# Attention and routed FFN on one core: FFN products moved ahead of the output projection, weights and bias rows widened to the whole array, tie ranks taken from a masked score row

### Which function is being tuned?

```python
q  = x @ Wq + bq
kv = (x @ Wdown + bdown) @ Wup + bup               # latent of 64
k, v = split(kv.reshape(B, T, 16, 32), 2, axis=-1)
att = softmax(einsum('bthd,btgd->bthg', q, k) / sqrt(16))   # 16 x 16 for each token
x = layernorm(x + einsum('bthg,btgd->bthd', att, v).reshape(B, T, 256) @ Wout + bout)
scores = einsum('bsd,d->bs', x, w_router)
top_scores, top_idx = top_k(scores, 512)
h = gelu(selected @ W1 + b1)                       # 256 -> 1024
update = sigmoid(top_scores) * (h @ W2 + b2)
x = layernorm(x.at[top_idx].add(update))
```

### What was edited?

The down-projection's weights are padded with zeros from 64 to 128 columns, and the three bias rows with zeros to 128 rows, so that these products use all of the array's rows and columns. On TensorE the turn, the FFN rows and, in two of eight iterations, the FFN hidden pieces come before the score row and the output projection; the other hidden pieces stay behind the column sums. The score row is written in the part of another accumulator, once with later tokens of the tile masked (an added bf16 product of the identity and a matrix of 0 and -3e38) and, for the tile before it, once without a mask. The VectorE pass for ties goes away: the comparison of a tile with its own masked row is summed by columns like the others, one more column product for each tile. ScalarE's order follows: half of the exponents come ahead of the residual, the score row's copy (now up to 256 wide) ahead of them, the kv copy behind. VectorE forms the variance behind the comparison instead of ahead of it. The excerpt leaves out the moved functions whose bodies stay as they were.

```diff
-        usual = {"route": r + 1, "scatter": slots(tiles, r + 1, 2), "load": r + 4, "turn": r + 5,
+        usual = {"route": r + 1, "scatter": slots(tiles, r + 1, 2), "load": r + 4, "apply": r + 5, "turn": r + 6,
...
+    def hidden_early(i):
+        return i < NT and (i - RANK) % TB in (7 % TB, 9 % TB)
...
-        wdown_sb = sb("wdown_sb", [P, KD, L])
+        wdown_sb = sb("wdown_sb", [P, KD, P])
...
-        bias_parts = sb("bias_parts", [3, NB], BF16)
-        ones_parts = sb("ones_parts", [3, P], BF16)
+        bias_parts = sb("bias_parts", [P, NB], BF16)
+        ones_parts = sb("ones_parts", [P, P], BF16)
...
-                    mm = pe.matmul(psKV[0:L, 0:P], wdown_sb[:, a, :], xT_sb[:, T % XR, a, :],
+                    mm = pe.matmul(psKV[:, 0:P], wdown_sb[:, a, :], xT_sb[:, T % XR, a, :],
                                    start=(a == 0), stop=(a == KD - 1))
                 mm.then_inc(lat_made, 1)
                 wait(pe, q_copied, T)
-                wait(pe, row_copied, T - 6 + 1)
                 if T < 3:
...
+                wait(pe, row_copied, T - 5 + 1)
                 pe.matmul(psKV[:], latT_sb[:], wup_sb[:], start=True, stop=True).then_inc(kv_made, 1)
...
+            def turn_score(i):
+                T = tile(i, 5)
+                if T is not None:
+                    pe.wait_ge(score_ready, T + 1)
+                    pe.wait_ge(lat_copied, min(i, NT - 1) + 1)
+                    pe.wait_ge(kv_copied, min(i, NT))
+                    wait(pe, row_copied, T)
+                    if T % TB:
+                        pe.matmul(psKV[:, 384:512], row_sb[:, (T - 1) % YR, SCORE:SCORE + 1].broadcast_to([P, P]),
+                                  ident[:], start=True, stop=True, is_transpose=True)
+                    pe.matmul(psKV[:, 256:384], row_sb[:, T % YR, SCORE:SCORE + 1].broadcast_to([P, P]), ident[:],
+                              start=True, stop=False, is_transpose=True)
+                    pe.matmul(psKV[:, 256:384], ident_b[:], hide_b[:], start=False, stop=True).then_inc(row_made, 1)
...
+                turn(i)
+                if hidden_early(i):
+                    form_hidden(i)
+                form_rows(i)
+                turn_score(i)
                 T = tile(i, 4)
                 if T is not None:
                     attention_out(T)
-                T = tile(i, 5)
-                if T is not None:
-                    pe.wait_ge(score_ready, T + 1)
-                    wait(pe, q_copied, min(i, NT - 1) + 1)
-                    wait(pe, row_copied, T)
-                    pe.matmul(psQ[:, 384:512], row_sb[:, T % YR, SCORE:SCORE + 1].broadcast_to([P, P]), ident[:],
-                              start=True, stop=True, is_transpose=True).then_inc(row_made, 1)
                 T = tile(i, 0)
                 if T is not None:
                     project_values(T)
                 T = tile(i, 6)
-                if T is not None and T % TB:
+                if T is not None:
                     b, n = divmod(T, TB)
                     pe.wait_ge(compared, T + 1)
-                    if n == 1:
+                    if n == 0:
                         wait(pe, rank_ready, b)
                         pe.matmul(psR[:, 0:TB], zeros_b[:], zeros_b[:, 0:TB], start=True, stop=False,
                                   skip_group_check=True)
-                    for j in range(n):
-                        mm = pe.matmul(psR[:, j:j + 1], beats[:, T % 2, j * P:(j + 1) * P], ones_col[:],
+                    for j in range(n + 1):
+                        mm = pe.matmul(psR[:, j:j + 1], beats[:, T % 2, (n - j) * P:(n - j + 1) * P], ones_col[:],
                                        start=False, stop=(n == TB - 1), skip_group_check=True)
                     mm.then_inc(summed, 1)
-                for b, f in due("hidden", i):
-                    n = b * FT + f
-                    if n == 0:
-                        pe.wait_ge(rest_loaded, 48)
-                    wait(pe, hid_ready, n - 1)
-                    if f < 2:
-                        pe.wait_ge(chosenT_copied, KD * (b + 1))
-                    for a in range(KD):
-                        mm = pe.matmul(psF[f % 2][:], w1_sb[:, a, f * P:(f + 1) * P], chosenT[:, a, :],
-                                       start=(a == 0), stop=(a == KD - 1))
-                    mm.then_inc(hid_made, 1)
-                for b, s in due("rows", i):
-                    n = b * KS + s
-                    if n == 0:
-                        pe.wait_ge(w2_centred, FT)
-                    pe.wait_ge(hid_ready, (b + 1) * FT)
-                    wait(pe, plus_ready, n - 1)
-                    bias_rows(psF[s % 2], BF, D)
-                    for f in range(FT):
-                        mm = pe.matmul(psF[s % 2][:, 0:D], hidT[:, f, s * P:(s + 1) * P], w2_sb[:, f, :],
-                                       start=False, stop=(f == FT - 1))
-                    mm.then_inc(proc_made, 1)
+                if not hidden_early(i):
+                    form_hidden(i)
                 T = tile(i, 3)
                 if T is not None:
                     sum_values(T)
-                for b in due_batch("turn", i):
-                    wait(pe, plus_ready, b * KS)
-                    for s in range(KS):
-                        pe.wait_ge(y_ready, b * KS + s + 1)
-                        for a in range(KD):
-                            mm = pe.transpose(psF[a][:, s * P:(s + 1) * P], chosen_x[:, b % 2, s, a * P:(a + 1) * P],
-                                              ident[:])
-                            if s == KS - 1:
-                                mm.then_inc(chosenT_made, 1)
...
+            def copy_row(i):
+                T = tile(i, 5)
+                if T is not None:
+                    act.wait_ge(row_made, T + 1)
+                    wait(act, compared, T)
+                    n = T % TB
+                    width = 2 * P if n else P
+                    nc.scalar.activation(score_row[:, S - (n + 1) * P:S - (n + 1) * P + width],
+                                         psKV[:, 256:256 + width], ACT.Copy).then_inc(row_copied, 1)
+            def exponents(T, h0, h1):
+                u = T % 2
+                if h0 == 0:
+                    act.wait_ge(max_ready, T + 1)
+                    wait(act, probs_ready, T - 1)
+                for h in range(h0, h1):
+                    e = nc.scalar.activation(expo[:, u, h * H:(h + 1) * H], logits[:, u, h * H:(h + 1) * H],
+                                             ACT.Exp, bias=neg_max[:, u, h:h + 1], accum_out=row_sum[:, u, h:h + 1])
+                if h1 == H:
+                    e.then_inc(exp_ready, 1)
...
+                copy_row(i)
+                if hidden_early(i):
+                    activate_hidden(i)
+                T = tile(i, 4)
+                if T is not None:
+                    if tile(i, 2) is not None:
+                        exponents(tile(i, 2), 0, HALF)
+                    act.wait_ge(attn_made, T + 1)
+                    if T >= YR:
+                        b = (T - YR) // TB
+                        act.wait_ge(scattered[b % 2], 16 * TB * (b // 2 + 1))
+                    nc.scalar.activation(row_sb[:, T % YR, 0:E], psW[:, 0:E], ACT.Identity,
+                                         bias=q_sb[:, T % QR, QE - 1:QE]).then_inc(resid_ready, 1)
+                T = tile(i, 0)
+                if T is not None:
+                    act.wait_ge(kv_made, T + 1)
+                    wait(act, pv_ready, 2 * (T - VR + 1))
+                    nc.scalar.activation(kv_sb[:, T % VR, :], psKV[:], ACT.Copy).then_inc(kv_copied, 1)
+                T = tile(i, 4)
+                if T is not None:
+                    act.wait_ge(resid_ready, T + 1)
+                    wait(act, stats1_ready, T - 1)
+                    wait(act, squared1, T)
+                    nc.scalar.activation(square_junk[:], row_sb[:, T % YR, 0:D], ACT.Square,
+                                         accum_out=squares1[:, T % 2:T % 2 + 1]).then_inc(squared1, 1)
                 T = tile(i, 2)
                 if T is not None:
-                    u = T % 2
-                    act.wait_ge(max_ready, T + 1)
-                    wait(act, probs_ready, T - 1)
-                    for h in range(H):
-                        e = nc.scalar.activation(expo[:, u, h * H:(h + 1) * H], logits[:, u, h * H:(h + 1) * H],
-                                                 ACT.Exp, bias=neg_max[:, u, h:h + 1], accum_out=row_sum[:, u, h:h + 1])
-                    e.then_inc(exp_ready, 1)
+                    exponents(T, H - HALF if tile(i, 4) is not None else 0, H)
...
-                    pool.tensor_tensor(rank_f[:], rank_part[:], ties[:, b % 2, :], ALU.add).then_inc(rank_added, 1)
+                    if b == 0:
+                        pool.wait_ge(index_step, TB + 3)
+                    pool.tensor_tensor(rank_f[:], rank_part[:], after_own[:], ALU.add).then_inc(rank_added, 1)
...
```

(122 more changed lines are left out.)

### What does the profiler show before the change?

The page is one execution under the profiler, slowest core; times in us unless marked ns, Lnnn a source line. Parts: engine busy times, 40 slices in busy tenths (PEclk is TensorE's granted clock), DMA queues, the critical chain, the costliest instruction groups (busy, mean ns, idle before and its releaser), DMA issues. The chain is left out here.

```text
span 889.8 us, 14823 instructions
## 1 busy us (share of the span) xinstructions
PE 791.8 (89%) x4363; PEld 574.7 (65%) x4363; DVE 761.7 (86%) x861; ACT 658.9 (74%) x2932; POOL 696.0 (78%) x359
## 2 busy tenths in 40 slices
PE   7497887778999998999999999999999998999893
PEld 3275665566667766786668766786668765775652
DVE  7999999999998999799998998799998999892100
ACT  2469877656998689977997788977997789865321
POOL 4368888899888999799987998799997999734602
PEclk9999999899999999999999998999999999999998
DMA  2300000110011110010101110111101110101200
GB/s 62 119 13 25 25 25 25 37 54 19 25 36 31 55 36 31 31 61 31 37 31 33 58 36 25 33 58 36 36 25 36 56 36 23 39 25 43 66 7 24
DMA packets 30328, 33.43 MB, mean 38 GB/s; under 512 B 4850, under 2 KB 27488, under 8 KB 30248
## 3 DMA queue, kind: packets, MB, share of 16 engines
q1 hardware_dynamic: 24874, 23.22, 8.2%
q0 software_dynamic: 4608, 8.48, 2.8%
q10 hardware_dynamic: 766, 0.79, 0.3%
HBM read 15.61 MB, written 21.10 MB: 41 GB/s over the span
## 5 line engine op out<-in xcount | busy, mean ns | idle before, releaser
L613 POOL TENSOR_TENSOR qk_prod<-q_sb,kv_sb 128x4096 f32<-128x4096 f32 (+3 forms) x64 | 509.8, 7965 | 25.0 <-ACT kv_sb L463 15.5
L493 ACT ACTIVATE expo<-logits,neg_max 128x16 f32<-128x16 f32 x1024 | 298.6, 294 | 8.6 <-DVE neg_max L707 8.3
L724 DVE TENSOR_TENSOR pv_prod<-psD,kv_sb 128x2048 f32<-128x2048 f32 x128 | 287.2, 2285 | 2.2
L704 DVE TENSOR_REDUCE logits<-qk_prod 128x256 f32<-128x4096 f32 x64 | 282.6, 4415 | 1.6 <-issue 1.3
L338 PE MATMUL psO<-ident,pv_prod 128*128 128x128 f32 x2048 | 249.9, 282 | 36.8 <-DVE pv_prod L724 36.8
L338 PEld LDWEIGHTS psO<-ident,pv_prod 128*128 128x128 f32 x2048 | 239.3, 146 | 60.4 <-issue 51.8
L493 ACT ACTIVATION_READ_ACCUMULATOR expo<-logits,neg_max 128x1 f32 x1024 | 192.8, 188 | 0.0
L387 PE MATMUL psF<-chosenT,w_sb 128*128 128x512 f32 x256 | 119.5, 612 | 2.3 <-ACT chosenT L543 2.1
L398 PE MATMUL psF<-w_sb,hidT 128*128 128x256 f32 x512 | 119.1, 386 | 0.0
L564 POOL TENSOR_TENSOR row_sb<-var,minus_half 128x2 f32<-128x2 f32 x64 | 46.1, 721 | 83.5 <-DVE var L741 82.8
L398 PEld LDWEIGHTS psF<-w_sb,hidT 128*128 128x128 f32 x512 | 94.6, 190 | 15.4
(11 more groups left out here) (108 smaller groups left out, 849.6 us busy)
## 6 DMA issues: line engine op xcount, KB each, us to landing
xT_sb<-xT SPq DMA_DIRECT2D x64, 128.0 KB, 2.1
out<-out_sb SPq DMA_DIRECT2D x64, 128.0 KB, 2.0
chosen_x<-chosen_dram SPq DMA_DIRECT2D x32, 130.0 KB, 2.5
w_sb<-W SPq DMA_DIRECT2D x2, 1024.0 KB, 6.3
chosen_dram<-row_sb,route POOLq DMA_INDIRECT x64, 2.4
out<-plus_sb,target POOLq DMA_INDIRECT x32, 2.5
wq_sb<-Wq ACTq DMA_DIRECT2D x1, 257.0 KB, 3.3
wout_sb<-Wout ACTq DMA_DIRECT2D x1, 256.0 KB, 5.1
```

Source lines behind the costliest of these rows:

```text
L493: e = nc.scalar.activation(expo[:, u, h * H:(h + 1) * H], logits[:, u, h * H:(h + 1) * H], ACT.Exp, bias=neg_max[:, u, h:h + 1], accum_out ...
L613: pool.tensor_tensor(products(T, 0, hp), heads(q_sb[:, T % QR, 0:hp * DH], 0, hp), keys(T, 0, hp), ALU.mult).then_inc(qk_pool, 1)
L704: dve.tensor_reduce(logits[:, R_ % 2, :], qk_prod[:, R_ % 2, :].rearrange("p (n d) -> p n d", d=DH), AX.X, ALU.add).then_inc(logits_ready, 1)
L724: dve.tensor_tensor(pv_prod[:, g0 * D:g1 * D].rearrange("p (g h d) -> p g h d", g=HALF, h=H), weight[:, g0:g1, :].unsqueeze(3).broadcast_t ...
```

### What were the times without the change?

| what | before |
|---|---|
| time, median of 3 runs (range) | 891.24 us (890.24 to 893.0) |
| profiled execution: its time / its span | 891.63 us / 889.8 us |
| granted TensorE clock, mean | 0.976 |
| busy over the span: PE / DVE / ACT / POOL | 89% / 86% / 74% / 78% |
| busy in 400 to 500 us: PE / DVE / ACT / POOL | 96.2 / 93.7 / 83.1 / 88.3 us of 100 |
| waits in 300 to 700 us: POOL for DVE's var (L741) / DVE for PE's FFN rows (L398) | 23.9 / 14.5 us |
| the tie pass (L777) / its accumulator read, mean in 300 to 700 us | 342 / 81 ns |
| start to start of two successive DVE logits reductions (L704) near 400 us | 11.66 us |

### What was predicted before the run?

The prediction took TensorE to set most of the pace. It summed 0.4 + 0.3 - 0.2 = 0.5 us per tile, gained by some 58 of 64 tiles: 29 us, hence 862 us, range 842 to 885.

### Did it help?

Run time went down by 1.3%.

| what | before | after |
|---|---|---|
| time, median | 891.92 us | 881.5 us (879.48 to 882.32) |
| ratio after / before | | 0.9872, 95% interval 0.985 to 0.9895 |
| profiled execution: time / span | 891.63 / 889.8 us | 879.48 / 877.7 us |
| granted TensorE clock, mean | 0.976 | 0.965 |
| busy in 400 to 500 us: PE / DVE / ACT / POOL | 96.2 / 93.7 / 83.1 / 88.3 us | 92.8 / 92.9 / 78.1 / 89.5 us |

What follows compares the result with a forecast made beforehand.

Steps and rivals of the forecast that it cites:

- 0.4 us from the widening: TensorE's down-projection, bias rows and query product: full-array shapes should return about 0.4 us per tile, estimated from timeline differences.
- less 0.2 us for added products: On TensorE: a second transposed row at 0.11 us, a mask product and one column sum add about 0.2 us together.
- TensorE sets most of the pace: Steady state, 12.5 us per tile: TensorE nearly full at 96.2 of 100 us; VectorE repeats every 11.66 us where not held up.
- Covered by FFN work, 0.3 us a tile: TensorE's wait for ScalarE's copy of the head sums, 0.40 us per tile, should mostly be covered, returning 0.3 us.
- The strongest way to the other side: FFN ahead of the output projection delays residual, variance, score; 0.9 us more per GpSimd round gives about 910 us; slower 0.09.
- doesn't bind first: VectorE loses the tie pass, 0.34 us, and its 0.08 us accumulator read; its floor falls to 11.25 us, not the limit.
- a price for changing between part and whole of the array: Assumed reason for TensorE's long gaps at the query product, the 64-column down-projection and the 3-row bias products.

### Why the direction was right and the size was wrong

The prediction summed, for 58 of 64 tiles, 0.4 us from the widening and 0.3 us from a covered TensorE wait, less 0.2 us for added products: 29 us. The kernel went from 891.92 to 881.5 us, ratio 0.9872 (0.985 to 0.9895).

**The main cause.** The widening is what made the kernel faster: alone on the kernel before it gave a ratio of 0.9869 (0.9845 to 0.9893), and the changed kernel without it measured 0.9986 (0.9968 to 1.0003). Taking away the tie pass gave 0.66% (with the pass put back into the changed kernel the ratio was 0.9938). What ate the rest is the place of the hidden pieces: two of eight iterations run them ahead of the output projection, and there residual and square come late on ScalarE, behind a gelu, a table load and eight exponents. VectorE forms the variance from them at the end of its iteration and waits for that, 2.4 us in each of those, 19.4 us in 400. With those hidden pieces behind the column sums again, and the rest of the change kept, the kernel took 865.35 us, ratio 0.9683 (0.9658 to 0.9708). That this is about the 29 us that were forecast is chance: neither of the forecast's two gains had its size. With only the eight exponents moved behind residual and square in those iterations it took 869.6 us.

**"TensorE sets most of the pace": the step that failed first.** From TensorE's 96% busy share the prediction concluded that nearly every tile gains what TensorE saves. But in six of the eight iterations of a batch VectorE waited for nothing, even where TensorE was busy all the time, and there TensorE's time is free: with the widening alone those six kept their length to 0.02 us, and TensorE's wait for the head sums grew from 12.9 to 21.3 us in 400. The other two, in which VectorE ran into TensorE's lag of the FFN iterations (13.14 and 15.67 us), fell by 2.4 us together in the batch looked at. The term was read too small for one iteration, 0.4 us where 0.59 was measured, and counted for far too many: 0.59 times 58 would be 34 us, and the run with the widening alone gave 12.

**"Covered by FFN work, 0.3 us a tile", less 0.2 us for added products: wrong in sign.** The two terms make the new order 0.1 us a tile shorter, 6 us in all. TensorE's wait for the head sums did vanish, from 12.9 to 0.0 us in 400. But the same order alone, without the widening and with the tie pass left in, gave a ratio of 1.0044 (1.0023 to 1.0064), 3.9 us longer. The iteration with the first FFN rows fell from 15.67 to 12.04 us, and the two with early hidden pieces rose from 11.54 to 14.27 and from 13.14 to 14.29. A wait was not removed but moved from the rows to the variance. This holds for the order with the early hidden pieces. What turn and rows ahead of the output projection are worth by themselves stays open: the kernel with the hidden pieces late is 1.9% below the widening alone by the ratios, and no run says how much of that is the tie pass.

**The strongest way to the other side was the right mechanism.** The prediction named it: FFN work ahead of the output projection delays residual, variance and score. But the sum had no term for it: it put the wait on GpSimd, at 0.9 us in each of GpSimd's rounds, and kept a chance of 0.09 for a slower kernel. The measured wait is VectorE's, since VectorE forms the variance last and cannot start its next reduction before; GpSimd's own wait for it went down, from 23.9 to 16.6 us. It costs 2.4 us, in a quarter of the iterations.

**VectorE "doesn't bind first": wrong.** It was the pace of six iterations in eight already. The prediction put the tie pass and its accumulator read at 0.42 us and VectorE's floor without them at 11.25; the two overlap their neighbours, and from the start of the pass to that of the next instruction it is 0.27 us. Without the pass four of the six are some 0.27 us shorter (11.65 became 11.40), but the steady batches keep little of it while VectorE waits for the variance: with the pass put back a batch takes 97.48 instead of 97.10 us, since the two iterations that wait become 0.8 us shorter.

**What was right:** that narrow products make TensorE's long gaps. A 64-column product and two 3-row products between products of the whole array cost 0.59 us in an iteration, in those products and in the ones behind them (2.35 us from the down-projection to the output projection, 1.76 with full shapes; both were widened in the same run). The prediction's guess at the reason, a price for changing between part and whole of the array, stays open. The Trainium skill's "TensorEngine Tiling (Array Packing)" states under "Key Properties" that a change of the tiling mode drains TensorE. It does not say that such products are such a change, and no run here shows a drain.

### What carries over to other kernels?

Before a busy share is turned into a sum, write down the start-to-start times of the engine that closes each iteration: a saving counts only in the iterations where that engine waits for what is shortened. When work moves ahead of a product, follow that product's result through every engine's fixed order to the next point where all wait, and price the work that now stands between. A change of several parts can hide a loss in one of them: the widening alone gave what the whole gave (880.62 and 881.5 us), and one line of the order was worth 16 us more.

### What did the runs show of the hardware that was not expected?

- A 3-row bf16 bias product of 258 columns took 0.20 us from its start to the next, with its rows padded to 128 it took 0.11; the fp32 query product behind it fell from 1.08 to 0.88 us at unchanged shape. The value product with 65 rows took 0.86 us in both kernels, so it showed no such cost.
- A table load of ScalarE took 1.28 us in each record, and in every switch between 300 and 700 us 1.30 to 1.32 us passed from the end of the instruction ahead of it to the start of the one behind it. The Trainium skill's "ScalarE: Activation LUTs", under "Rules for kernel authors", budgets about 2.7 us for a switch to another set of functions. The trace does not agree with that budget; the switch takes little longer here than the load itself.
- The order that halves the number of these loads saves ScalarE 20.4 us in 400 us, but the kernel with twice as many took 865.35 us against 881.5: saving the loads had put a gelu, a load and eight exponents ahead of the residual.
